# Square roots on ScalarE, sums over block pairs and turned PSUM writes in a conv, attention and expert kernel

## What was changed

- Group norm and the first norm, and the last two quarters of the third norm, take their square root on ScalarE (the epsilon as its bias) and the reciprocal on VectorE; GpSimd's powers for them are gone. A small activation on a spare element stands ahead of each such stretch, and one with Tanh or Exp behind it, where the function's table is to be loaded.
- Group norm's sums: VectorE first adds two halves of x1 (and two blocks of squares), so that TensorE has 8 matmuls instead of 16 for the mean, and 4 instead of 8 for the variance. The mean's sum lies in PSUM in another order, and its reduction goes over two axes.
- The q and modulator matmuls write their columns turned into PSUM, and ScalarE and VectorE read PSUM in order.

```diff
@@ -262,6 +262,7 @@
         nmax, rsum, rinv, rg, gbh = (tiny(1) for _ in range(5))
         gmean, gvar, grstd = (tiny(B) for _ in range(3))
         half_neg = tiny(NBP)
+        eps, eps_root = tiny(1), tiny(1)
         hsumV = sb("hsumV", [P, P])
         lmean, lvar, lrstd = tiny(NBP), tiny(NBP), tiny(NBP)
         tsum = tiny(NBP)
@@ -407,15 +408,16 @@
 
             pe.wait_ge(S("ld_middle"), 16)
             for k in range(NK):
-                pe.wait_ge(S("x1_done"), k + 1)
-                for w in range(4 * (k % 2), 4 * (k % 2) + 4):
-                    at_rows = lambda x: x.rearrange("p (n a) -> p n a", a=2)[:, :, k // 2]
-                    ins = mm(at_rows(PS[2][:, 0:BH]), K["gnavg"], at_rows(cols(x1C, w, BH)), start=(k == 0 and w == 0), stop=(k == 3 and w == 7))
+                if k % 2:
+                    pe.wait_ge(S("x1_pair"), k // 2 + 1)
+                    for w in range(4):
+                        ins = mm(cols(PS[2], k // 2, P), K["gnavg"], sqC[:, (k // 2) * BANK + w * P:(k // 2) * BANK + w * P + P],
+                                 start=(w == 0), stop=(w == 3))
             ins.then_inc(S("gn_ps"), 1)
-            for k in range(NK):
-                pe.wait_ge(S("sq_done"), k + 1)
-                for w in (2 * k, 2 * k + 1):
-                    ins = mm(PS[3][:, 0:BH], K["gnavg"], cols(sqC, w, BH), start=(w == 0), stop=(w == 7))
+            for k in range(2):
+                pe.wait_ge(S("sq_pair"), k + 1)
+                for w in (4 * k, 4 * k + 1):
+                    ins = mm(PS[3][:, 0:BH], K["gnavg"], cols(sqC, w, BH), start=(w == 0), stop=(w == 5))
             ins.then_inc(S("gn_ps"), 1)
 
             for k in range(NK):
@@ -461,7 +463,7 @@
 
             for k in range(NK):
                 pe.wait_ge(S("gelu"), 9 + k)
-                mm(PS[k][:, :], K["q"], by_image(xcC, k), start=True, stop=True).then_inc(S("q_ps"), 1)
+                mm(turned_image(PS[k], 0), K["q"], by_image(xcC, k), start=True, stop=True).then_inc(S("q_ps"), 1)
 
             out_b = lambda b: cols(PS[4 + b // 4], b % 4, P)
             pe.wait_ge(S("x1P_ready"), 1)
@@ -474,7 +476,7 @@
 
             def modulate(k):
                 pe.wait_ge(S("q_sb"), k + 1)
-                mm(PS[k][:, :], K["mod"], by_image(sumC, k), start=True, stop=True).then_inc(S("mod_ps"), 1)
+                mm(turned_image(PS[k], 0), K["mod"], by_image(sumC, k), start=True, stop=True).then_inc(S("mod_ps"), 1)
 
             def project_out(k):
                 pe.wait_ge(S("qm_ready"), k + 1)
@@ -821,6 +823,7 @@
             for a in range(2):
                 act.dma_start(cols(xR, a, 1024), x_v[:, a, :]).then_inc(S(f"ld_x{a}"), 16)
 
+            act.wait_ge(S("half_ready"), 2)
             for k in (0, 2):
                 act.wait_ge(S("xz_ps"), k + 1)
                 act.activation(cols(xT, k), PS[k][:, :], ACT.Copy).then_inc(S("xz_a"), 1)
@@ -837,6 +840,9 @@
             for k in range(NK):
                 act.wait_ge(S("gn_xc"), k + 1)
                 act.activation(cols(sqC, k), cols(xcC, k), ACT.Square).then_inc(S("sq_done"), 1)
+            act.activation(eps_root, eps, ACT.Sqrt)
+            act.wait_ge(S("gn_sb"), 1)
+            act.activation(grstd, gvar, ACT.Sqrt, bias=eps).then_inc(S("gn_root"), 1)
             act.wait_ge(S("ld_middle"), 16)
             for k in range(NK):
                 act.wait_ge(S("ctx_ps"), k + 1)
@@ -873,7 +879,7 @@
             mean_tanh(4)
             for k in range(NK):
                 act.wait_ge(S("q_ps"), k + 1)
-                act.activation(turned_image(qC, k), PS[k].rearrange("p (w n) -> p w n", w=W2), ACT.Identity, bias=K["bq"]).then_inc(S("q_sb"), 1)
+                act.activation(cols(qC, k), PS[k][:, :], ACT.Identity, bias=K["bq"]).then_inc(S("q_sb"), 1)
 
             def square(n, k):
                 name, value = {1: ("ln_xc", k + 1), 2: ("win_added", 2 * (k // 2) + 2), 3: ("t_add", 2 * k + 2), 4: ("ln_xc", NK + k + 1)}[n]
@@ -890,10 +896,22 @@
                 act.activation(projT[0:C, k * BANK:(k + 1) * BANK], PS[4 + k % 2][0:C, :], ACT.Tanh, bias=K["bp"][0:C, :])\
                     .then_inc(S("tanh_sb"), 1)
 
-            for k in range(NK - 1):
-                square(1, k)
+            def root(n, k):
+                g = slice(8 * k, 8 * k + 8)
+                act.wait_ge(S("ln_var"), NK * (n - 1) + k + 1)
+                act.activation(lrstd[:, g], lvar[:, g], ACT.Sqrt, bias=eps, scale=1.0 / C).then_inc(S("ln_root"), 1)
+
+            act.activation(eps_root, eps, ACT.Sqrt)
+            square(1, 0)
+            square(1, 1)
+            root(1, 0)
+            square(1, 2)
+            root(1, 1)
+            square(1, 3)
+            root(1, 2)
             turned_out(0)
-            square(1, 3)
+            root(1, 3)
+            act.activation(eps_root, eps, ACT.Tanh)
             def gate_tanh(k):
                 act.wait_ge(S("wg_ps"), k + 1)
                 act.activation(gexp[:, 8 * k:8 * k + 8], PS[6 + k % 2][:, 8 * k:8 * k + 8], ACT.Tanh, scale=0.5).then_inc(S("gate_tanh"), 1)
@@ -911,8 +929,7 @@
                 gate_tanh(k)
                 weighted_high(k - 1)
             weighted_high(NK - 1)
-            act.wait_ge(S("gate_tanh"), NK)
-            act.activation(gexp[:, 0:1], gexp[:, 0:1], ACT.Exp)
+            act.activation(eps_root, eps, ACT.Exp)
 
             act.wait_ge(S("moe_low"), 2)
 
@@ -995,12 +1012,15 @@
                 act.activation(v3[:, 4 * k:4 * k + 4, :], PS[4 + k % 4].rearrange("p (n l c) -> p n l c", l=2, c=C)[:, :, 0], ACT.Copy)\
                     .then_inc(S("v3_high"), 1)
 
+            act.activation(eps_root, eps, ACT.Sqrt)
+            root(3, 2)
             act.wait_ge(S("eo_ps"), CHUNKS * NE)
             act.activation(moeC[:, :], PS[7][:, :], ACT.Copy).then_inc(S("moeC_sb"), 1)
             split_high(1, 0)
             split_high(1, 1)
             square(3, 3)
             split_high(1, 2)
+            root(3, 3)
             parts_out(1, 0)
             parts_out(1, 1)
             value_high(0)
@@ -1110,6 +1130,7 @@
                 return x.unsqueeze(axis).to_broadcast(shape)
 
             dve.memset(half_neg, -0.5).then_inc(S("half_ready"), 1)
+            dve.memset(eps, 1e-5).then_inc(S("half_ready"), 1)
             for k in (1, 3):
                 dve.wait_ge(S("xz_ps"), k + 1)
                 dve.tensor_copy(cols(xT, k), PS[k][:, :]).then_inc(S("xz_d"), 1)
@@ -1147,21 +1168,28 @@
                 w0 = 4 * (k % 2)
                 TT(x1_v[:, w0:w0 + 4, :, :, k // 2], PS[4 + k % 2][:, :].rearrange("p (w b s) -> p w b s", w=4, b=B),
                    cols(xTb, k).rearrange("p (w b s) -> p w b s", w=4, b=B), ALU.add).then_inc(S("x1_done"), 1)
+                if k % 2:
+                    dve.wait_ge(S("x1_done"), k + 1)
+                    TT(cols(sqC, k // 2).rearrange("p (w b s) -> p w b s", w=4, b=B), x1_v[:, 0:4, :, :, k // 2], x1_v[:, 4:8, :, :, k // 2],
+                       ALU.add).then_inc(S("x1_pair"), 1)
 
             per_image = lambda x: x[:, 0:BH].rearrange("p (b h) -> p b h", b=B)
             whb = lambda x: x.rearrange("p (w b h) -> p w b h", w=W2, b=B)
             dve.wait_ge(S("gn_ps"), 1)
-            RED(gmean, per_image(PS[2]), AX.X, ALU.add).then_inc(S("dve_wrote"), 1)
+            RED(gmean, PS[2][:, 0:BH].rearrange("p (a b s) -> p b a s", a=2, b=B), AX.XY, ALU.add).then_inc(S("dve_wrote"), 1)
             dve.wait_ge(S("dve_wrote"), step())
             for k in range(NK):
                 TT(whb(xcC)[:, 2 * k:2 * k + 2], whb(x1C)[:, 2 * k:2 * k + 2], gmean.unsqueeze(1).unsqueeze(3).to_broadcast([P, 2, B, H]),
                    ALU.subtract).then_inc(S("gn_xc"), 1)
+            for k in range(2):
+                dve.wait_ge(S("sq_done"), 2 * k + 2)
+                TT(cols(sqC, 2 * k), cols(sqC, 2 * k), cols(sqC, 2 * k + 1), ALU.add).then_inc(S("sq_pair"), 1)
             dve.wait_ge(S("gn_ps"), 2)
-            RED(gvar, per_image(PS[3]), AX.X, ALU.add).then_inc(S("dve_wrote"), 1)
+            RED(gvar, per_image(PS[3]), AX.X, ALU.add).then_inc(S("gn_sb"), 1)
+            dve.wait_ge(S("gn_xc"), NK)
+            dve.wait_ge(S("gn_root"), 1)
+            dve.reciprocal(grstd, grstd).then_inc(S("dve_wrote"), 1)
             dve.wait_ge(S("dve_wrote"), step())
-            TS(gvar, gvar, 1e-5, None, ALU.add).then_inc(S("gn_sb"), 1)
-            dve.wait_ge(S("gn_xc"), NK)
-            dve.wait_ge(S("gn_rstd"), 1)
             for k in range(NK):
                 xk = whb(xcC)[:, 2 * k:2 * k + 2]
                 TT(xk, xk, grstd.unsqueeze(1).unsqueeze(3).to_broadcast([P, 2, B, H]), ALU.mult).then_inc(S("xn_ready"), 1)
@@ -1215,7 +1243,7 @@
 
             def modulated(k):
                 dve.wait_ge(S("mod_ps"), k + 1)
-                TS(turned_image(modC, k), PS[k].rearrange("p (w n) -> p w n", w=W2), K["bmod"], 100.0, ALU.add, ALU.min).then_inc(S("dve_wrote"), 1)
```

(25 more changed lines are left out.)

## The computation

```python
x = _L0_conv_ref(x, ...)
x = x + _L1_conv_ref(_gn(x), ...)       # group norm, 32 groups of 2 channels
t = _to_tokens(x)
t = t + _L2_attn_ref(_ln_t(t), ...)     # first norm
t = t + _L2_ffn_ref(_ln_t(t), ...)      # second norm, 16 experts
t = t + _L3_attn_ref(_ln_t(t), ...)     # third norm
t = t + _L3_ffn_ref(_ln_t(t), ...)      # fourth norm

def _gn(v, G=32, eps=1e-05):
    g = v.reshape(B_, H_, W_, G, C_ // G)
    m = jnp.mean(g, axis=(1, 2, 4), keepdims=True)
    s = jnp.var(g, axis=(1, 2, 4), keepdims=True)
    return ((g - m) / jnp.sqrt(s + eps)).reshape(v.shape)

def _ln_t(v, eps=1e-05):
    m = jnp.mean(v, axis=-1, keepdims=True)
    s = jnp.var(v, axis=-1, keepdims=True)
    return (v - m) / jnp.sqrt(s + eps)

# in _L1_conv_ref, behind the convolutions:
modulator = jnp.clip(context_all @ w_mod + b_mod, -100.0, 100.0)
query = jnp.clip(query, -100.0, 100.0)
out = query * modulator @ w_proj + b_proj
```

## Where the time went without the edit

| what | us |
| --- | --- |
| median of 3 runs (514.63 to 516.82) | 516.1 |
| the profiled execution: its own time | 513.25 |
| the profiled execution: its span | 511.5 |
| PE, DVE, ACT, POOL busy in the span | 454.0, 364.4, 305.1, 294.6 |
| a small ScalarE activation, 128x8 (L899) | 0.18 |
| a small VectorE reciprocal, 128x2 (L1466) | 0.16 |
| a VectorE operation on 128x512 (L1148, L1240) | 0.69 |
| a table load of ScalarE (ahead of L864, at 54.22) | 1.28 |
| a power on GpSimd: 128x16 (L1587); 128x8 (L1620), mean of 16 | 2.94; 1.82 |

### Profiler output for the unedited kernel

The page is one execution under the profiler, slowest core; times in us unless marked ns, Lnnn a source line. Parts: engine busy times, 40 slices in busy tenths (PEclk is TensorE's granted clock), DMA queues, the critical chain, the costliest instruction groups (busy, mean ns, idle before and its releaser), DMA issues.

```text
span 511.5 us, 7401 instructions
## 1 busy us (share of the span) xinstructions
PE 454.0 (89%) x2151; PEld 352.9 (69%) x2151; DVE 364.4 (71%) x652; ACT 305.1 (60%) x564; POOL 294.6 (58%) x224
## 2 busy tenths in 40 slices
PE   5786999897796989999999999999878994999995
PEld 3563599774375758878887888877567884666663
DVE  2243243767668979898989898989866668498665
ACT  3102314141255377777788787878678774688883
POOL 2202459830505049988989898898965005077664
PEclk9697999999586589999999999999999995999999
DMA  7995420030000078455445554441000000000001
GB/s 250 434 293 77 82 42 0 22 70 14 0 0 1 3 264 323 172 197 203 177 165 184 193 199 164 164 172 78 0 2 2 1 1 0 1 0 21 13 21 31
DMA packets 18671, 51.59 MB, mean 101 GB/s; under 512 B 4432, under 2 KB 13264, under 8 KB 14160
## 3 DMA queue, kind: packets, MB, share of 16 engines
q1 hardware_dynamic: 18352, 50.17, 28.9%
q10 hardware_dynamic: 288, 1.05, 0.6%
HBM read 47.28 MB, written 1.31 MB: 95 GB/s over the span
## 4 chain that ended last, share of the span: by engine, by line
issue 33%; POOL 28%; PE 21%; DVE 12%; ACT 3%; DMA 2%; POOLq 1%; DVEq 0%; SPq 0%; ACTq 0%
POOL hidl L1636 13%; POOL relwl L1690 6%; DVE hid L1412 2%; PE ps L684 2%; PE ps L538 2%; PE ps L452 2%; POOL sumV L1604 2%; POOL small L1620 2%; POOL prodV L1602 1%; POOL x1P L1592 1%; PE ps L550 1%; PE ps L675 1%; PE ps L400 1%; PE ps L504 1%; DVE small L1231 1%
## 5 line engine op out<-in xcount | busy, mean ns | idle before, releaser
L1636 POOL TENSOR_TENSOR hidl<-hid,hidh 128x512 fp32r<-128x512 f32 x126 | 163.0, 1297 | 39.4 <-ACT hidh L968 31.6
L968 ACT ACTIVATE hidh<-hid 128x512 fp32r<-128x512 f32 x126 | 79.6, 632 | 39.7 <-DVE hid L1412 38.9
L1405 DVE TENSOR_TENSOR prod<-dsp,ps 128x512 f32<-128x512 f32 x128 | 88.0, 688 | 20.0 <-PE ps L568 7.7
L1412 DVE TENSOR_TENSOR hid<-prod,ps 128x512 f32<-128x512 f32 x128 | 87.0, 681 | 0.0
L947 ACT ACTIVATE ps<-ps 128x512 f32<-128x512 f32 x128 | 74.2, 580 | 0.0
L1620 POOL TENSOR_TENSOR small<-small 128x8 f32<-128x8 f32 x16 | 28.9, 1815 | 72.7 <-DVE small L1233 72.7
L1690 POOL TENSOR_TENSOR relwl<-relw,relwh 128x512 fp32r<-128x512 f32 x32 | 41.0, 1283 | 31.7 <-DVE relwh L1561 31.7
L563 PE MATMUL ps<-yS,W1h 128*128 128x512 f32 (+1 forms) x128 | 52.5, 410 | 2.0 <-ACT ps L947 2.0
L592 PE MATMUL ps<-hidh,W3hl 128*128 128x512 f32 x124 | 49.2, 397 | 1.8 <-POOL hidl L1636 1.8
L564 PE MATMUL ps<-yS,W1l 128*128 128x512 f32 (+1 forms) x128 | 50.7, 396 | 0.0
L568 PE MATMUL ps<-yS,W2l 128*128 128x512 f32 (+1 forms) x128 | 50.7, 396 | 0.0
(11 more groups left out here) (250 smaller groups left out, 887.8 us busy)
## 6 DMA issues: line engine op xcount, KB each, us to landing
dsp<-dsp_rows SPq DMA_DIRECT2D x31, 1024.0 KB, 4.6
band_w<-in_band SPq DMA_DIRECT2D x1, 3584.0 KB, 21.4
band_w<-in_band SPq DMA_DIRECT2D x1, 2560.0 KB, 13.4
band_w<-in_band SPq DMA_DIRECT2D x1, 1536.0 KB, 7.8
late<-in_late SPq DMA_DIRECT2D x1, 1242.0 KB, 24.7
xR<-in_x ACTq DMA_DIRECT2D x2, 512.0 KB, 5.2
w1raw<-in_L_ffn_w SPq DMA_DIRECT2D x2, 512.0 KB, 27.3
w2raw<-in_L_ffn_w SPq DMA_DIRECT2D x2, 512.0 KB, 12.3
```

Of the source, the lines that this page charges most:

```text
L968: act.activation(hidh[e % 4][:, :], hid[e % 4][:, :], ACT.Copy).then_inc(S("hidh_sb"), 1)
L1405: TT(prod[e % 2][:, :], dsp[e // 4][:, e % 4, :], PS[2 + e % 2][:, :], ALU.mult).then_inc(S("prod_sb"), 1)
L1412: TT(hid[e % 4][:, :], prod[e % 2][:, :], PS[4 + e % 2][:, :], ALU.mult).then_inc(S("hid_sb"), 1)
L1636: TT(hidl[e % 4][:, :], hid[e % 4][:, :], hidh[e % 4][:, :].bitcast(F32), ALU.subtract).then_inc(S("hidl_sb"), 1)
```

## Measured

The kernel now needs 1.0% less time.

The changed kernel took 510.05 us (median of 4, 509.55 to 511.31) beside 515.6 for the kernel before (4 executions): ratio 0.9895, interval 0.9865 to 0.9925. In a later comparison on one chip, with 11 executions of it beside 16 of the kernel before, it was 510.34 against 513.27: ratio 0.9936, interval 0.9909 to 0.9962. The kernel before scatters from 511.3 to 518.1 us from one execution to the next, the changed one from 509.3 to 511.3, so the first ratio flatters it; the gain is nearer 3 us than 5. Both profiled executions of the changed kernel (511.31 and 511.16) lie at the upper end of its scatter.

A forecast was written before the change was run, and what follows sets the result against it. The prediction took the kernel around the change as one serial chain without a full resource. Gains of 4.3 + 1.8 - 0.2 + 0.6 = 6.5 us, less 0.5 for the clock, gave 510.1 us, range 507.2 to 513.0.

The forecast's parts named there:

- group norm's sums: In group norm: pair additions and fewer matmuls save 1.2 us at the mean and 0.3 at the variance.
- group norm: Group norm, 32 to 50 us: fewer matmuls and the moved root together save 4.3 us.
- modulator: Modulator: VectorE's turned eviction falls from 1.15 to 0.69 us, four times 0.46, saving 1.8 us.
- first norm: First norm: GpSimd's powers are not on the chain, reciprocals cost VectorE about 0.2 us: -0.2.
- third norm: Third norm, last quarter: scaling waited 1.53 us for GpSimd, ScalarE behind it idled only 0.69; saves 0.6 us.
- the clock: Before the ctx matmuls: fewer matmuls leave TensorE idle, which may hold its clock at the lower level; 0.5 us off.
- group norm's root: In group norm: square root and reciprocal, about 0.5 us with hand-overs, replace added epsilon and power, 3.3; saves 2.8 us.
- The strongest way to the other side: TensorE's strided PSUM writes at half speed, tables reloaded between roots, eight times 1.28 us: 520 us; slower given 0.03.

The follow-up runs named there:

- run 16: Not a run's label but a count: the unchanged kernel before, executed 16 times in the later comparison on one chip, 513.27 us.

## Afterwards

### Why the prediction had the time right and group norm's sums wrong

The prediction was 510.1 us, 6 below the 516.1 of the kernel before, from four terms: group norm 4.3, modulator 1.8, first norm -0.2, third norm 0.6, less 0.5 for the clock. The changed kernel takes 510.05 and 510.34 us. But the kernel before is at 513.3 when it is run 16 or 30 times, so the gain is 2.9 us (ratio 0.9936, interval 0.9909 to 0.9962), half of what was summed. That the time was met is luck: the median of three executions that the sum started from was 2.8 us too high, and the sum of the gains was 3.1 us too large. The two profiled executions differ by 2.0 us in their spans.

The main cause of what the change brings is group norm's root. With that alone put into the kernel before, it took 510.21 us beside 513.22 (ratio 0.9933, interval 0.9899 to 0.9967), as much as the whole change. GpSimd's power on 128x16 had taken 2.94 us in the middle of a serial chain; from the variance's reduction to the scaling it is now 1.16 us instead of 3.76. With the root alone the stretch behind it, to the first convolution, was shorter too, 10.82 us instead of 11.72, with the ctx matmuls back at the upper clock sooner; up to 0.34 of that can be scatter. The prediction said 2.8 us saved, it was 2.6: the root with the epsilon as its bias took 0.31 us, not 0.18, and the reciprocal 0.25, not 0.16. The Trainium skill, on its page "ScalarE: Activation LUTs", section "What ACT_TABLE_LOAD costs", says that each operand given as a column of 128 values adds about 93 ns to an activation. The trace has somewhat more between two of one size: a root of 8 columns with such a bias took 0.30 us, a Tanh of 8 columns without one 0.18.

The step that failed is the one on the sums: that 8 matmuls instead of 16 for the mean and 4 instead of 8 for the variance save 1.2 and 0.3 us. The first saved 0.96; its last four matmuls took 1.16 us, where four times 0.24 had been put. The second cost 1.80: from the mean's reduction to the variance's it took 7.43 us instead of 5.63. TensorE was idle from 35.0 to 38.7 us, 3.65 us instead of 1.91, because the variance's matmuls now wait for two squares and their addition, and it had fewer matmuls ahead of that. The granted clock fell from 1.00 to 0.50, and the variance's 8 instructions took 3.78 us, as long as the 16 before. The Trainium skill says on its page "TensorE: Matmul & The Clock Gate", Part 1, that the clock depends on how busy TensorE has been lately; the rows agree. The prediction had seen the clock only for the ctx matmuls behind, as 0.5 us; from the scaling to the first convolution it did take 0.36 us longer.

Two runs show that the 1.80 us are the clock's and not the duration of the pair additions. In one, matmuls that nothing reads filled TensorE's idle time and the pair additions were kept: the clock stayed at 1.00, the variance's matmuls took 1.99 us, the stretch between the reductions 5.64, the ctx matmuls 3.70 instead of 6.63, and the kernel 505.67 us (ratio 0.9852, interval 0.9817 to 0.9886), 4.7 us under the changed kernel beside the same runs. Even then that stretch is no shorter than the 5.63 before: the 0.3 us summed for it were not there at the upper clock either, since the matmuls start 1.74 us later (3.61 us behind the mean's reduction instead of 1.87) and last 1.73 less. In the other run, with the old sums put back into the changed kernel, the stages up to the convolutions were 2.1 us shorter and the time 508.96 us (0.9906, 0.9867 to 0.9944); for the whole time the intervals overlap, so there only the stages show it. Whether the longer wait alone let the clock fall, or the thinner mean matmuls too, no run separates. So group norm gave 1.76 us up to the scaling, where 4.3 had been summed, and 1.40 up to the first convolution.

The modulator, said to give 1.8 us by VectorE's turned evictions: right, and a little less. They fell from 1.15 to 0.75 us, not to 0.69, and with the turned writes alone the stretch from the first eviction of the modulator to the first norm's first projection went from 17.19 to 15.64 us. The total of that run, 513.02 beside 513.22, is too coarse to show it (interval 0.9949 to 1.0017).

The first norm, said to cost 0.2 us with its roots on ScalarE because GpSimd's powers were hidden behind TensorE: they were all but hidden. With the powers back on GpSimd the same stretch took 15.63 us against 15.48, so the roots gave 0.15. The Tanh load (1.28 us at 131.32) delayed no matmul.

The third norm, said to give 0.6 us: mis-sized, it gave 0.05 (13.01 to 12.96 from the last expert eviction to the attention). VectorE's wait of 1.53 us was gone, and the scaling of the last quarter started 1.28 us earlier, 5.28 us behind that eviction. But GpSimd's powers had also held back GpSimd's additions of the mean, which stand behind them in its program. Now these started 3.0 us after the eviction instead of 7.5, and the scaling beside them took 1.30 us instead of 0.69. ScalarE, still copying values, went on with its result 0.38 us later instead of 0.04 and took 0.67 instead of 0.63, and the split behind it took 1.38 instead of 1.14. That is 1.23 of the 1.28. With the powers back on GpSimd the same scaling took 0.69 us again. The Trainium skill, page "SBUF — State Buffer", section "Who interferes with whom", says that a VectorE instruction with two inputs in SBUF contends with a GpSimd instruction that reads SBUF; both are of that kind here and the durations agree. The quarter before fits too: its scaling started 0.01 us ahead of GpSimd's first addition and took 0.69, and that addition took 1.59, the last one 1.04. A run that holds only the GpSimd additions back was not made.

The strongest way to the other side, slow strided writes and tables reloaded between the squares, 520 us: neither came. TensorE's six instructions of 512 turned columns took 2.74 us as before, and no table load lies between the one at 112.19 and the Tanh load at 131.32, so the squares run under the root's table.

What stays open is the stretch from the attention's first windowed sum to the second norm: 11.15 us in the profiled execution before and 12.89 in both of the changed kernel, 12.89 with the layer norms' roots back on GpSimd, 12.90 with group norm's root alone, 11.51 with the turned writes alone, 11.58 with the old sums put back and 11.28 with TensorE kept busy. In the long ones TensorE's granted clock was 0.50 to 0.53 from 144 to 152 us, in the kernel before it was back at 1.00 by 152. Each profiled execution with the long stretch lies above the median of its kernel (with the root alone it was the slowest of ten, 513.47 us where the fastest took 507.56), and each with the short one at the median or below. That speaks for something that changes from one execution to the next. Whether the change makes it likelier or it falls by chance, no run here tells.

### What to carry to other kernels

In a serial stretch count TensorE's work twice: what it costs, and what its absence does to the clock of the matmuls that come after it. An addition on VectorE that halves the matmuls also makes them start later; here the two were equal at the upper clock (1.74 against 1.73 us), and the lower clock behind the longer idle time cost 1.80 us more. So look at the granted clock in windows of 2 us around the place before changing it. Work that nothing reads held the clock here and brought 4.7 us. The small power on GpSimd between two faster engines was the part worth moving (3.0 us); an engine that is set free by such a move starts its next work earlier, and that can run beside the very instruction that was to gain.

### What the runs showed of the hardware

- TensorE writes PSUM with a step of 8 elements as fast as in order: 6 instructions of 512 columns in 2.74 us either way, at a granted clock of 1.00. VectorE's eviction of 128x512 took 1.15 us writing SBUF turned and 0.75 in order, ScalarE's 1.15 to 1.20 and 0.69.
- A switch of ScalarE's table to the square root cost 1.28 us of the engine and 0.01 more before the next instruction (38.72 to 40.01). The Trainium skill gives 1.28 for the load too and a drain of about 1.38 us beside it ("ScalarE: Activation LUTs", "What ACT_TABLE_LOAD costs"); here the squares had ended 0.02 us before the load started and no drain shows, and the measurement decides.
- The same kernel's time goes with the clock that it is granted: single executions of the kernel before with a mean clock of 0.934 took 511.3 to 511.7 us, those with 0.921 or 0.922 took 515.3 to 518.1.
